# A 128-column clear on GpSimd behind each gather of the second layer of an edge-list attention kernel

## The chip, the cores and the metric

The kernel runs on one core of one Trainium2 chip. The metric is the time of one execution in device microseconds (us). The engines are TensorE (PE in the profile; PEld is its weight load), VectorE (DVE), ScalarE (ACT), GpSimd (POOL) and SyncE (SP), which issues the plain transfers.

## The reference

Two attention layers over one sparse graph of 2048 nodes with 256 features in 8 heads, each followed by a residual sum and a layer norm. The adjacency matrix `adj` is 2048 x 2048.

```python
# layer one: dot-product attention over the edges of adj
scores = einsum('hnd,hmd->hnm', q * SCALE, k); scores = where(adj > 0, scores, NEG_FILL)
x = layernorm(x + einsum('hnm,hmd->hnd', softmax(scores), v))
# layer two: additive attention over the same edges
h = (x @ W_w.T + W_b).reshape(N, 8, 32)
e = leaky_relu(s_src[:, None, :] + s_dst[None, :, :], 0.2); e = where(adj == 0, -1e9, e)
x = layernorm(x + elu(einsum('ijh,jhd->ihd', softmax(e, axis=1), h)))
```

## The kernel before

The kernel does not form the 2048 x 2048 scores. It lists the edges of the 16 tiles of 128 rows, packs them into 78 chunks of up to 128 edges, and works chunk by chunk. The tiles stand in seven groups (`GROUPS`) of 8, 16, 12, 16, 9, 11 and 6 chunks, so that the chunks (q) of group 0 are 0 to 7, of group 1 8 to 23, of group 2 24 to 35, of group 3 36 to 51, of group 4 52 to 60, of group 5 61 to 71 and of group 6 72 to 77.

For each chunk an indirect DMA issued by GpSimd (line 1079) gathers the rows at the far ends of its edges, one row to a partition, into a ring in SBUF: rows of `kv` in layer one, rows of `table` in layer two. `table` is what layer one leaves in memory: for each node its 264 projected values and 8 scores. The gathers of layer two can start only when all of it is stored and the last products of layer one are made.

In layer two a group then goes through these stages:
- `score`, VectorE, lines 1675 and 1679: it waits until all gathers of the group have landed (`arrived`), then adds the two parts of each edge's score.
- `turn`, TensorE, line 1414: three transposes; `scan`, VectorE, lines 1692 to 1697: the running maximum; `exp`, ScalarE, line 1234; `back`, TensorE, line 1421: the weights turned back, which counts `weight_turned`.
- `weigh`, VectorE, line 1726: the gathered rows times their weights, two chunks at a time; `sums`, TensorE, line 1447: each chunk's selection matrix times the weighed rows, in float32, added up in the bank `po` of the tile. The last matmul of some batches counts `sums_done`.
- for each tile `norm_a` (VectorE, `divide`, lines 1491 and 1493), which waits for `sums_done`, then `elu` (ScalarE), `norm_b` (VectorE), the norm (`refine`, `emit`) and the store of the tile by SyncE. `fill` (TensorE, line 1428) starts the bank of the next tile and waits until `norm_a` has read it.

GpSimd's part in layer two is the 78 gathers alone. Besides the start, a gather waits in two cases. Chunk q from 44 on waits until the ring's place is free (`weighted_ready`). And `plan.behind` keeps it from running too far ahead: the gathers of chunks 18, 34, 46, 62 and 71 wait until `back` of group 0, 1, 2, 3 and 4 is done (`weight_turned`).

The order of the work on every engine is not written out by hand. `all_stages` describes each stage by `put(engine, cost, rank, stage, *after, lag)`, and `Order.flat` walks through the stages with these costs, each time taking from those that could begin the one with the lowest rank; the rank is lowered by `FORESIGHT` (0.1) times the chain of costs that follows the stage. Every engine then issues its stages in that one order and waits at each for what it needs. So a cost in `put` is no work: it moves stages against each other. A gather stands there with 1.25 in both layers, and a lag of 2.5 to its landing.

Helper objects of class `Steps` order the work of one engine: `own.did(x)` counts x, and `own.wait()` waits until all that has been counted is done.

Of the kernel before, what the change touches and what calls it, by code (L numbers as in the profile page):

```python
# [14 lines left out]
P = 128  # L15
# [169 lines left out]
class Order:  # L185
# [8 lines left out]
    def put(self, engine, time, rank, stage, *after, lag=0.15, holds=None, frees=None):  # L194
        after = {a for a in after if a}
        if stage[0] in self.last:
            after.add(self.last[stage[0]])
        self.last[stage[0]] = stage
        self.stages[stage] = (engine, time, rank, after, lag, holds, frees)
# [57 lines left out]
def all_stages(plan):  # L257
# [3 lines left out]
    put = o.put  # L261
# [9 lines left out]
    def listed(q):  # L271
        g = plan.group_of_q(q)
        return ("find_big", (q - plan.q0[g]) // 4 * 4 + 3) if g == BIG_GROUP else ("find", g)
# [48 lines left out]
    def gather_stages(layer, g):  # L322
        for q in range(plan.q0[g], plan.q0[g] + plan.C[g]):
            after = [("weigh",) + where[plan.batch_of[layer, q - RING[layer]]]] if q >= RING[layer] else []
            if layer == 0:
                after += [listed(q), ("mean_v", 3) if q >= V_FIRST else None]
            else:
                after += [("store", NK - 1), ("weigh",) + where[len(where) // 2 - 1], ("back", 1, plan.behind(q) - 1) if plan.behind(q) else None]
            put("POOL", 1.25, 100 * layer + g, ("gather", layer, q), *after, lag=2.5)

    def edge_stages(layer, g):
        n, rank = layer * NG + g, 100 * layer + g
# [76 lines left out]
    for g in range(NG):  # L409
        list_stages(g)  # L410
        gather_stages(0, g)
        edge_stages(0, g)
# [13 lines left out]
    for g in range(NG):  # L426
        gather_stages(1, g)
        edge_stages(1, g)
# [322 lines left out]
def edge_pass(nc, block, x, adj, kv, w_nat, wT, w_b, a, out, table, needed, out_stored):  # L751
# [17 lines left out]
    with ExitStack() as ctx:  # L769
        def sb(name, shape, dt=F32):  # L770
            return ctx.enter_context(nc.sbuf_tensor(name, shape, dt))
# [102 lines left out]
        y_out = prod[:, 1, :].rearrange("p (i c) -> p i c", c=C)  # L874
        xts = [sb("e_xt", [P, C]), count0]
        norms = sb("e_norms", [P, 3, 4])
        total, neg_mean, squares = norms[:, 0, :], norms[:, 1, :], norms[:, 2, :]
        var_eps = sb("e_var_eps", [P, 4])
        minus_half = sb("e_minus_half", [P, 1])
# [19 lines left out]
        def s(name):  # L899
            if name not in S:  # L900
                S[name] = sem("e_" + name)
            return S[name]
# [30 lines left out]
        def landing(layer, q):  # L933
            return ring_loaded[q % RING[0] if layer == 0 else q % RING[1] // 2]
# [44 lines left out]
        def _(sp):  # L979
# [6 lines left out]
            def load_x(g):  # L986
                n, k0, _, _ = lens(g)
                t0 = GROUPS[g][0]
                sp.dma_start(xres[:, k0:k0 + n, :], x[t0 * P:(t0 + n) * P, :].rearrange("(t p) c -> p t c", p=P)).then_inc(x_loaded[g], 16)
# [40 lines left out]
        def _(pool):  # L1030
            own = Steps(pool, s("pool_step"))
# [32 lines left out]
            for stage in stages:  # L1064
                if stage[0] == "gather":
                    _, layer, q = stage
# [10 lines left out]
                    if layer and plan.behind(q) > plan.behind(q - 1):  # L1077
                        pool.wait_ge(s("weight_turned"), NG + plan.behind(q))
                    nc.gpsimd.indirect_dma_start(out=rings[layer][:, q % RING[layer], :], out_offset=None, in_=kv if layer == 0 else table,  # L1079
                                                 in_offset=bass.IndirectOffsetOnAxis(ap=col_i[:, q:q + 1], axis=0)).then_inc(landing(layer, q), 16)  # L1080
                elif stage[0] == "left_1":
                    g = stage[1]
                    n, k0, _, _ = lens(g)
# [5 lines left out]
                elif stage[0] == "left_2":  # L1089
                    g = stage[1]  # L1090
# [28 lines left out]
                elif stage[0] == "filled":  # L1119
                    g = stage[1]  # L1120
# [3 lines left out]
                elif stage[0] == "flags":  # L1124
                    g = stage[1]
# [26 lines left out]
                elif stage[0] == "spread":  # L1152
                    g = stage[1]
# [9 lines left out]
        def _(act):  # L1163
# [3 lines left out]
            for stage in stages:  # L1167
# [5 lines left out]
                elif stage[0] == "count":  # L1173
                    g = stage[1]
                    n, k0, _, _ = lens(g)
                    ks = slice(k0, k0 + n)
                    act.wait_ge(s("sgn_ready"), k0 + n)
                    own.did(nc.scalar.activation(half[:, ks], signs[:, ks], ACT.Copy, bias=-0.25, scale=0.5))
                    nc.scalar.activation(middle[:, ks], signs[:, ks], ACT.Copy, bias=float(BASE) + 0.5, scale=0.5).then_inc(s("counted"), 1)
                elif stage[0] == "check":  # L1180
                    g = stage[1]
                    n, k0, _, _ = lens(g)
                    K = KEEP[g]
                    act.wait_ge(s("kept_ready"), g + 1 - (g > BIG_GROUP))
# [602 lines left out]
def resnorm_gnn(nc, x, xT, adj, kv, kT, v, w_nat, wT, w_b, a, out, table, sdT_dram):  # L1787
    with nc.sbuf_tensor("needed", [1, 1], I32) as needed:
        with nc.semaphore("out_stored_even") as even, nc.semaphore("out_stored_odd") as odd:
            with nc.Block() as block:  # L1790
                seen = edge_pass(nc, block, x, adj, kv, w_nat, wT, w_b, a, out, table, needed[:], [even, odd])
                general_pass(nc, block, x, xT, adj, kT, v, wT, w_b, a, out, sdT_dram, needed[:], [even, odd], seen)
# [28 lines left out]
```

## Time and profile before

| | us |
|---|---|
| median of 3 runs | 424.2 (424.16 to 425.78) |
| the profiled execution, its own time | 424.03 |
| the profiled execution, span of its instructions | 422.3 |
| from the first gather of layer two to the end of the span | 160.4 |
| busy in the span: PE, DVE, ACT, POOL | 242.4, 302.8, 165.1, 214.8 |

The span runs from the first to the last instruction of the profile, and 1.7 us lie around it. Times of rows are us from the start of the span. In a row of a timeline the bracket at the end tells how long the engine was idle before the instruction and what ended that; "remote" means that the semaphore's update came more than 1.5 us after the end that the profile gives for the instruction that makes it, so that it is put to nobody; the ends of matmuls are modelled.

### The profile page before, as it was taken

Reading aid. Unit: us, or ns where it says so; the run is one execution under the profiler, and the core shown is the slowest. Engines: PE = TensorE matmul, PEld = TensorE weight load, DVE = VectorE, ACT = ScalarE, POOL = GpSimd, SP = SyncE. Lnnn points to the kernel's source line nnn. Section 1 sums busy time; section 2 is a strip of 40 time slices with the busy share of each in tenths; the row PEclk is TensorE's granted clock in tenths of the full one; section 3 lists DMA queues with packets and bytes.
Section 4 is the critical chain, followed back from the end, with each engine's and each line's share of the span. In section 5 each row is a group of like instructions: output and inputs, shape, how many; then the busy total and the mean of one; then the engine's idle time right before and its main releaser. Section 6 shows DMA issues by size and latency. Waiting matters only on the chain.

```text
span 422.3 us, 5130 instructions
## 1 busy us (share of the span) xinstructions
PE 242.4 (57%) x1238; PEld 169.8 (40%) x1238; DVE 302.8 (72%) x840; ACT 165.1 (39%) x466; POOL 214.8 (51%) x327
## 2 busy tenths in 40 slices
PE   0572654824596687887678679160237506295690
PEld 0452422613265465564455455040025304183460
DVE  2995989999999999999998759540154313577683
ACT  5412665242462655565435352000102104535546
POOL 7237754371757867617837212777617770073200
PEclk9995575776588689769899995557559656677897
DMA  8965747752877665305604201444304540143201
GB/s 298 337 193 153 250 150 241 262 154 90 302 257 222 234 250 154 102 28 141 167 25 105 74 29 34 110 111 115 106 15 109 136 115 21 50 103 83 79 25 56
DMA packets 24514, 57.91 MB, mean 137 GB/s; under 512 B 6592, under 2 KB 14912, under 8 KB 22432
## 3 DMA queue, kind: packets, MB, share of 16 engines
q0 software_dynamic: 10032, 31.77, 27.0%
q1 hardware_dynamic: 14448, 25.77, 17.4%
q8 instruction: 12, 0.20, 0.2%
q14 instruction: 22, 0.18, 0.1%
HBM read 53.20 MB, written 4.33 MB: 136 GB/s over the span
## 4 chain that ended last, share of the span: by engine, by line
DVE 22%; PE 14%; issue 10%; another core or an unknown queue 10%; ACT 3%; DVEq 1%; POOL 0%; ACTq 0%; POOLq 0%
PE e_po L1447 10%; DVE e_search L1713 3%; DVE e_raw L1523 2%; DVE e_weighted L1726 2%; DVE e_y L1493 2%; DVE e_prod L1652 2%; DVE e_left L1726 1%; DVE e_run L1694 1%; PE e_po L1428 1%; DVE e_run L1692 1%; DVE e_search L1508 1%; DVE e_rden L1491 1%; PE e_pj L1470 1%; DVE e_y L1749 1%
## 5 line engine op out<-in xcount | busy, mean ns | idle before, releaser
L1079 POOL DMA_INDIRECT e_ring<-in_kv,e_col_i x78 | 79.2, 1015 | 68.7 <-DVE e_col_i L1625 26.0
L1079 POOL DMA_INDIRECT e_ring<-table,e_col_i x78 | 74.1, 950 | 59.8 <-PE e_pl L1421 29.3
L1447 PE MATMUL e_po<-e_weighted,e_sel_edges 128*128 128x264 f32 x158 | 50.0, 457 | 9.5 <-DVE e_weighted L1726 6.6
L1428 PE MATMUL e_po<-e_mean_row,e_diagonal 128*128 128x264 f32 x64 | 25.3, 486 | 47.7 <-issue 33.4
L1491 DVE RECIPROCAL e_rden<-e_po 128x8 f32<-128x8 f32 x32 | 6.5, 204 | 58.5 <-remote 40.6
L1447 PEld LDWEIGHTS e_po<-e_weighted,e_sel_edges 128*128 128x128 f32 x158 | 33.0, 224 | 19.9 <-DVE e_weighted L1726 9.8
L1523 DVE MAX8 e_raw<-e_search 128x8 bf16<-128x512 bf16 (+2 forms) x56 | 38.7, 724 | 0.8
L1172 ACT ACTIVATE e_search<-e_search 128x2048 bf16<-128x2048 int32 x16 | 30.5, 1907 | 19.9 <-DVE e_raw L1523 12.1
L1394 PE MATMUL e_pq<-e_left,e_sel_rows 128*128 128x256 bf16 x156 | 34.0, 316 | 0.0
L1428 PEld LDWEIGHTS e_po<-e_mean_row,e_diagonal 128*128 128x128 f32 x64 | 12.4, 227 | 52.4 <-issue 51.6
L1447 PE MATMUL e_po<-e_left,e_search 128*128 128x264 f32 x84 | 30.8, 534 | 1.7 <-DVE e_left L1726 1.7
L1726 DVE TENSOR_TENSOR e_weighted<-e_ring,e_pc 128x528 f32<-128x528 f32 (+1 forms) x42 | 27.2, 677 | 3.0 <-PE e_pc L1421 2.0
L1652 DVE TENSOR_TENSOR e_prod<-e_pq,e_ring 128x512 f32<-128x512 f32 (+1 forms) x40 | 25.3, 669 | 2.1 <-remote 1.1
L1277 ACT ACTIVATE e_left<-e_y 128x256 f32<-128x256 f32 x16 | 6.6, 413 | 50.3 <-issue 39.3
L1394 PE MATMUL e_pq<-e_xres,e_sel_rows 128*128 128x256 bf16 x78 | 24.7, 317 | 2.4 <-DVE e_prod L1652 2.4
L1447 PEld LDWEIGHTS e_po<-e_left,e_search 128*128 128x128 f32 x84 | 22.5, 271 | 8.1 <-DVE e_left L1726 2.5
L1508 DVE TENSOR_TENSOR e_search<-e_search,e_code 128x2048 bf16<-128x2048 bf16 x16 | 19.9, 1241 | 6.8 <-ACT e_search L1172 6.7
L1662 DVE TENSOR_REDUCE e_score<-e_prod 128x32 f32<-128x1024 f32 (+3 forms) x21 | 24.0, 1144 | 0.7
L1195 ACT ACTIVATE e_diagonal<-e_ident,e_filled 128x128 f32<-128x128 f32 x32 | 12.6, 398 | 24.1 <-issue 16.8
L1394 PEld LDWEIGHTS e_pq<-e_left,e_sel_rows 128*128 128x128 bf16 x156 | 17.3, 111 | 5.6
L1414 PE MATMUL e_pc<-e_ident,e_score 128*64 128x128 f32 (+5 forms) x30 | 6.7, 345 | 22.0 <-DVE e_score L1662 11.3
L1447 PE MATMUL e_po<-e_weighted,e_search 128*128 128x264 f32 x44 | 16.6, 535 | 3.8 <-issue 2.2
(221 smaller groups left out, 588.3 us busy)
## 6 DMA issues: line engine op xcount, KB each, us to landing
e_search<-in_adj SPq DMA_DIRECT2D x16, 1024.0 KB
table<-e_hx SPq DMA_DIRECT2D x16, 136.0 KB
e_ring<-in_kv SPq DMA_DIRECT2D x1, 2112.0 KB, 13.1
out<-e_prod SPq DMA_DIRECT2D x16, 128.0 KB
e_ring<-in_kv,e_col_i POOLq DMA_INDIRECT x78
e_ring<-table,e_col_i POOLq DMA_INDIRECT x78
e_xres<-in_x SPq DMA_DIRECT2D x2, 512.0 KB, 5.9
e_xres<-in_x SPq DMA_DIRECT2D x3, 256.0 KB, 6.3
```

The costliest lines, as they stand in the source:

```text
L1079: nc.gpsimd.indirect_dma_start(out=rings[layer][:, q % RING[layer], :], out_offset=None, in_=kv if layer == 0 else table, in_offset=bass.I ...
L1172: nc.scalar.activation(vals[:, k % 2, :], adj_tile[:, k % 2, :], ACT.Sign, accum_out=signs[:, k:k + 1]).then_inc(s("sgn_ready"), 1)
L1195: nc.scalar.activation(diagonal[:, n % 3, :], ident[:], ACT.Copy, scale=filled[:, k:k + 1]).then_inc(s("diagonal_ready"), 1)
L1394: last = nc.tensor.matmul(pq[b % 2][:, j * C:(j + 1) * C], sel(q0 + c0 + j), upper(x_parts[part])[:, 0, :], start=(part == 0), stop=(part ...
L1428: nc.tensor.matmul(po[n % 2][:, 0:CV], diagonal[:, n % 3, :], mean_row[:], start=True, stop=False)
L1447: last = nc.tensor.matmul(po[n % 2][:, 0:CV], selection(layer, q, 1)[:, 0, :], weighted[plan.weighed_into(b)][:, j * CV:(j + 1) * CV], sta ...
L1508: st.did(v.tensor_tensor(tile_vals, tile_vals, code[:].bitcast(BF16), ALU.mult))
L1523: last = v.max(raw[:, i * TOP:(i + 1) * TOP], segs[:, i])
L1652: v.tensor_tensor(prod[:, i % 2, 0:m * C].rearrange("p (c k) -> p c k", c=m), pq[b % 2][:, 0:m * C].rearrange("p (c k) -> p c k", c=m), ri ...
L1662: ins = v.tensor_reduce(score[:, n % 2, 1 + c0:1 + c0 + m, :].rearrange("p c h -> p (c h)"), by_head(products), AX_X, ALU.add)
L1713: v.tensor_scalar(selection(1, q, 1)[:, 0, :], row_no[:], row_of[:, q:q + 1], None, ALU.is_equal).then_inc(s("chosen"), 1)
L1726: v.tensor_tensor(weighted[plan.weighed_into(b)][:, 0:m * CV].rearrange("p (c h d) -> p c h d", c=m, d=D1), rings[layer][:, at:at + m, lo: ...
```

## The change

Behind each gather of layer two GpSimd waits until its own last counted step is done and then clears a tile of 128 columns of float32 in all partitions, `e_spacing`, that nothing reads. The gather does not wait for the clear, and no other engine does. In the planner's description a gather of layer two costs 1.5 in place of 1.25; one of layer one stays at 1.25.

```diff
--- before.py
+++ after.py
@@ -326,7 +326,7 @@
                 after += [listed(q), ("mean_v", 3) if q >= V_FIRST else None]
             else:
                 after += [("store", NK - 1), ("weigh",) + where[len(where) // 2 - 1], ("back", 1, plan.behind(q) - 1) if plan.behind(q) else None]
-            put("POOL", 1.25, 100 * layer + g, ("gather", layer, q), *after, lag=2.5)
+            put("POOL", (1.25, 1.5)[layer], 100 * layer + g, ("gather", layer, q), *after, lag=2.5)
 
     def edge_stages(layer, g):
         n, rank = layer * NG + g, 100 * layer + g
@@ -874,6 +874,7 @@
         y_out = prod[:, 1, :].rearrange("p (i c) -> p i c", c=C)
         xts = [sb("e_xt", [P, C]), count0]
         norms = sb("e_norms", [P, 3, 4])
+        spacing = sb("e_spacing", [P, P])
         total, neg_mean, squares = norms[:, 0, :], norms[:, 1, :], norms[:, 2, :]
         var_eps = sb("e_var_eps", [P, 4])
         minus_half = sb("e_minus_half", [P, 1])
@@ -1078,6 +1079,9 @@
                         pool.wait_ge(s("weight_turned"), NG + plan.behind(q))
                     nc.gpsimd.indirect_dma_start(out=rings[layer][:, q % RING[layer], :], out_offset=None, in_=kv if layer == 0 else table,
                                                  in_offset=bass.IndirectOffsetOnAxis(ap=col_i[:, q:q + 1], axis=0)).then_inc(landing(layer, q), 16)
+                    if layer:
+                        own.wait()
+                        own.did(nc.gpsimd.memset(spacing[:], 0.0))
                 elif stage[0] == "left_1":
                     g = stage[1]
                     n, k0, _, _ = lens(g)
```

## Rows read from the trace of the kernel before

**Rows 1.** The page, part 5: the gathers of layer two

```profile
L1079 POOL DMA_INDIRECT e_ring<-table,e_col_i x78 | 74.1, 950 | 59.8 <-PE e_pl L1421 29.3
```

**Rows 2.** Windows: start:end, length, busy of PE, PEld, DVE, ACT, POOL, clock, DMA

```profile
261.90:422.30 160.40, 71.66 (x225) 50.67 (x224) 74.26 (x228) 45.55 (x133) 74.12 (x78) 0.68 0.31 82
...
369.10:380.20 11.10, 10.94 (x37) 8.87 (x38) 7.85 (x20) 3.92 (x13) 8.58 (x9) 0.72 0.39 100
...
394.30:422.30 28.00, 13.03 (x50) 8.95 (x48) 18.67 (x60) 16.59 (x48) 0.00 (x0) 0.83 0.14 45
```

**Rows 3.** Timeline of GpSimd: start, length (us), line, operation, count, idle before it

```profile
261.90 1.06 POOL L1079 DMA_INDIRECT e_ring<-table,e_col_i  x1 [1.59 <-issue]
...
263.26 0.95 POOL L1079 DMA_INDIRECT e_ring<-table,e_col_i  x1 [0.30 <-issue]
...
303.34 0.95 POOL L1079 DMA_INDIRECT e_ring<-table,e_col_i  x1 [0.30 <-issue]
...
313.24 0.95 POOL L1079 DMA_INDIRECT e_ring<-table,e_col_i  x1 [8.95 <-PE e_pl L1421]
...
315.36 0.94 POOL L1079 DMA_INDIRECT e_ring<-table,e_col_i  x1 [1.17 <-issue]
...
347.86 0.95 POOL L1079 DMA_INDIRECT e_ring<-table,e_col_i  x1 [0.30 <-issue]
...
369.17 0.94 POOL L1079 DMA_INDIRECT e_ring<-table,e_col_i  x1 [20.36 <-PE e_pl L1421]
...
393.31 0.95 POOL L1079 DMA_INDIRECT e_ring<-table,e_col_i  x1 [0.30 <-issue]
```

**Rows 4.** Timeline of all engines in the two long runs of gathers

```profile
284.15 1.05 PE L1447 MATMUL e_po<-e_left,e_search 128*128 128x264 f32 x4
...
300.72 0.21 DVE L1491 RECIPROCAL e_rden<-e_po 128x8 f32<-128x8 f32 x1 [19.35 <-remote]
...
304.39 0.90 PE L1414 MATMUL e_pl<-e_ident,e_score 128*128 128x128 f32 x3 [1.63 <-issue]
...
309.79 0.95 DVE L1692 TENSOR_TENSOR_SCAN e_run<-e_pens,e_pl 128x384 f32<-128x384 bf16 x1 [5.46 <-remote]
...
330.19 3.73 PE L1447 MATMUL e_po<-e_left,e_search 128*128 128x264 f32 x8
...
347.20 0.21 DVE L1491 RECIPROCAL e_rden<-e_po 128x8 f32<-128x8 f32 x1 [16.36 <-remote]
...
349.02 1.97 PE L1447 MATMUL e_po<-e_left,e_search 128*128 128x264 f32 x4
...
353.52 0.21 DVE L1491 RECIPROCAL e_rden<-e_po 128x8 f32<-128x8 f32 x1 [4.92 <-remote]
```

**Rows 5.** Timeline: the last gather of shorter runs, and VectorE after it

```profile
136.23 0.95 POOL L1079 DMA_INDIRECT e_ring<-in_kv,e_col_i  x1 [0.30 <-issue]
...
138.95 0.55 DVE L1692 TENSOR_TENSOR_SCAN e_run<-e_pens,e_pc 96x192 f32<-96x192 bf16 x1 [0.22 <-remote]
...
231.46 0.94 POOL L1079 DMA_INDIRECT e_ring<-in_kv,e_col_i  x1 [0.31 <-issue]
...
233.64 0.69 DVE L1652 TENSOR_TENSOR e_prod<-e_pq,e_ring 128x512 f32<-128x512 f32 x1 [1.14 <-remote]
...
382.13 0.21 DVE L1491 RECIPROCAL e_rden<-e_po 128x8 f32<-128x8 f32 x1 [2.95 <-PE e_po L1447]
```

**Rows 6.** Timeline of GpSimd at the start: clears of 128 columns

```profile
2.91 0.19 POOL L1034 MEMSET e_ident<- 128x128 f32 x1
...
3.05 0.19 POOL L1035 MEMSET e_shifted<- 128x128 f32 x1
```

**Rows 7.** Timeline: scores of groups one, two and six of layer two

```profile
303.72 0.29 DVE L1675 TENSOR_TENSOR e_score<-e_src,e_ring 128x128 f32<-128x128 f32 x1 [0.43 <-issue]
...
318.98 0.26 DVE L1675 TENSOR_TENSOR e_score<-e_src,e_ring 128x96 f32<-128x96 f32 x1 [1.15 <-DMA e_ring<-table,e_col_i]
...
401.96 0.21 DVE L1675 TENSOR_TENSOR e_score<-e_src,e_ring 128x48 f32<-128x48 f32 x1 [0.24 <-DVE e_shift L1764]
```

## The prediction, made before the changed kernel had run

> **What bounds the kernel now.** I read the page first, then the windows, then the timelines of layer two. Layer one is not touched but for the order of its stages, so the question is what sets the 160.4 us from its end to the end of the span. No engine is full there: VectorE is busy 74.26, TensorE 71.66, GpSimd 74.12 us [rows 2]. GpSimd does nothing but 78 gathers of 0.95 us, and it idles 59.8 us between them [rows 1]. In a run they start every 1.25 us (0.95 and 0.30 of issue) [rows 3], so all 78 would take 97.5 us; they take 132.4 us from the first start to the end of the last, since the run stops three times: before chunk 34 (8.95 us), 62 (20.36) and 71. At the long stops GpSimd waits for the weights of an earlier group [rows 3], and that group is late for another reason.
>
> It shows in the timeline of all engines [rows 4]. The matmuls that complete `sums_done` for the first tile end, by the profile, at 285.20. VectorE waits for that semaphore, nothing else runs, and it goes on at 300.72: 15.5 us late. The three transposes of group 1 end at 305.29, the scan starts at 309.79: 4.5 late. The sums of group 2 end at 333.92, the division starts at 347.20: 13.3 late. The last one, 350.99 to 353.52, is 2.5 late. The profile calls these waits remote. In sum 35.8 us, all on TensorE's completions, all in or just after a run of gathers. Short runs show the same, smaller [rows 5]: after 8 gathers VectorE gets its transposes 1.8 us after the last gather's end (137.18 to 138.95), after 5 1.2 us, after 9 1.9 us (380.2, the end of the second window of rows 2, to 382.13). After the run of 27 it is 4.7 us (348.81 to 353.52), after that of 34 5.5 us (304.29 to 309.79) [rows 3, 4]. These five lie on a line: 0.5 us and 0.145 us for each gather. I read it so: something that TensorE's completions share with the gathers takes about 1.25 + 0.145 = 1.40 us for a gather, and gathers come every 1.25 us, so it falls behind by 0.145 us with each and catches up when they stop. Inside a long run a completion can be held much longer than that line says (15.5 and 13.3 us); the line does not explain how long. What the shared thing is, no row tells.
>
> **The change, part by part.** The clear: 128 columns of float32 take 0.19 us on GpSimd, and two in a row start 0.14 us apart [rows 6]. Low bound of the new distance of two gathers: 1.25 + 0.14 = 1.39 us. High bound: a gather behind another kind of instruction took 1.06 us and not 0.95 (the one at 261.90) [rows 3]; 1.06 + 0.02 + 0.19 + 0.30 = 1.57 us. I take 1.50, nearer to the high one, since now each gather has a clear ahead of it. The Trainium skill (Perfetto Trace Analysis, GPSIMD Engine Instruction) calls a GpSimd instruction's span unreliable and wants start-to-start distances; by it the low bound would be the value, and the sum 394.6.
>
> The wait ahead of the clear (`own.wait`) is for the clear before, made over 1 us earlier: nothing. Behind it in GpSimd's queue stand only clears and gathers. The gather does not wait for the clear. No DMA and no queue of SP is added. Work of 78 x 0.25 = 19.5 us is thus put on GpSimd, wholly in its one line of gathers.
>
> What the 19.5 us do depends on the lateness. With 1.50 us between gathers against 1.40 us of service nothing piles up, so I take the lateness as gone, down to what a run of a few gathers shows. Then gather q starts at 261.9 + 1.5 q and a score follows its last gather by 3.6 us (chunk 35: 315.36 to 318.98 [rows 3, 7]). From a score to the weights there go 9.5 us in group 1 (303.72 to 313.24), 5.0 without the 4.5 late ones. So:
> - group 1: chunk 23 at 296.4, score 300.0, weights 305.0. Chunk 34, which waits for them, is due at 312.9: no stop.
> - group 3: chunk 51 at 338.4, score 342.0, weights 347. Chunk 62 is due at 354.9: no stop.
> - group 4: chunk 61 at 353.4, score 357.0, weights 362. Chunk 71 is due at 368.4: no stop.
> - last group: chunk 77 at 261.9 + 115.5 = 377.4, score 381.0.
>
> Before, that score was at 401.96 and the span ended 20.3 us later [rows 7, 2]. So the span ends at 401.3. That the engines keep up I take from their 74 us of work, now in 139. The profiled execution has 1.7 us around its span: 403.0, against its 424.03; the median is 0.17 above that. By terms: -28.8 and -7.0 of lateness that VectorE no longer waits, which is 35.8, less 14.8 that the slower gathers take back, is -21.0. With 1.39 us the last gather starts at 368.9: 394.6. With 1.57 us at 382.8: 408.4.
>
> The planner's 1.5: it moves stages of VectorE, TensorE and ScalarE in layer two against each other; gathers now come later in its model, so norms move ahead of scores. It adds no work. No row prices a norm that stands in a bad place, nor a good one; the nearest are the short waits of rows 5, at most 1.9 us, which I keep as the bound on either side, with 0 taken. In layer one nearly every stage leads to the gathers of layer two, so their ranks fall together: 0.
>
> **The rivals.**
> - Partly cured. Lateness that is halved still delays group 1 by less than the slack of 7.9 us, but group 2 and with it group 3 come 6.6 us later and chunk 62 waits; about 8 us of gain are lost: 411. For it: two completions were held far longer than the line says, so the line is not the whole of it.
> - Not cured. If lateness comes from a gather being under way and not from their rate, or if the clear slips into the 0.30 us of issue, the stops stay as they are: the clears of 33 gathers (8.3 us) fit the stop of 8.95, those of 27 the stop of 20.36, and the time is 424, up to 427 where one doesn't fit. The Trainium skill (SBUF — State Buffer, Who interferes with whom) says that a DMA never contends with a compute engine and that TensorE waits on no one. By that rule there is nothing here for a slower pace to cure. Rows 4 and 5 speak against it as a full account: the late completions stand only at runs of gathers.
> - Slower, one mechanism: a held completion is let go after a number of gathers, not after a time. In the first run it came 31 gathers in (261.90 to 300.72), in the second 25 (315.36 to 347.20). With 0.25 us more for each, VectorE's two long waits grow by 7.8 and 6.3 us, both straight on the path: 438. It decides as soon as the hold survives the new pace. Against it: the line of the five ends, which follows time.
>
> **How the numbers follow.** Cured 0.58, partly 0.16, not cured 0.14, slower 0.12. The predicted time is that of the first. The range has its ends of pace, 394.6 and 408.4 with 2 us for the order, the partial case and the uncured one: 391 to 427; outside lie the slower case and a few in a hundred beyond the lower end. A measurement here can tell about 0.5% (2.1 us). Faster: 0.58 + 0.16 = 0.74. Of the uncured case 0.09 is within 0.5% and 0.05 above; slower is 0.05 + 0.12 = 0.17. The likeliest case alone: 392 to 411.
>
> **What would show it.** Right: in GpSimd's timeline gathers about 1.5 us apart, 78 clears between them and no stop before chunks 34, 62 and 71; no remote wait of VectorE above 1.5 us at lines 1491 and 1692 in layer two; the score of the last group near 381. Wrong: gathers still 1.25 us apart; remote waits of over 5 us still there; or lateness gone and the time above 415, which would mean that VectorE or TensorE does not keep up, or that the new order puts a wait in their way.

## The result, and the profile after

The changed kernel takes 419.1 us (median of 10 runs, 415.8 to 422.8), the kernel before 424.2 in the same set (423.6 to 427.5): ratio 0.986, interval 0.982 to 0.989. The forecast was 403. So it became faster, as forecast, by 5.1 us and not by 21. The profiled execution took 418.67 us, its span is 417.0. The two were run again beside each other twice: 417.3 against 425.4 us, ratio 0.988 (0.980 to 0.997), and 420.5 against 421.2, ratio 1.003 (0.997 to 1.009). Over the three sets the gain is thus some 1%, and in the last it can't be told from nothing. Every ratio in this document is against the faster ones of the runs of the kernel before, whose runs spread by up to 17 us in a set; a comparison of the medians gives more.

The first thing that I looked for was the distance of the gathers. GpSimd's timeline of the changed kernel, at its start in layer two and around the middle:

```profile
start us, us, engine line op out<-in xcount [idle before <-releaser]
264.68 1.06 POOL L1080 DMA_INDIRECT e_ring<-table,e_col_i  x1 [1.57 <-issue]
265.74 0.29 POOL L1084 MEMSET e_spacing<- 128x128 f32 x1
266.19 0.95 POOL L1080 DMA_INDIRECT e_ring<-table,e_col_i  x1 [0.16 <-issue]
...
325.23 0.95 POOL L1080 DMA_INDIRECT e_ring<-table,e_col_i  x1 [0.17 <-issue]
326.18 0.22 POOL L1084 MEMSET e_spacing<- 128x128 f32 x1
326.56 0.95 POOL L1080 DMA_INDIRECT e_ring<-table,e_col_i  x1 [0.17 <-issue]
327.51 0.22 POOL L1084 MEMSET e_spacing<- 128x128 f32 x1
337.44 0.95 POOL L1080 DMA_INDIRECT e_ring<-table,e_col_i  x1 [9.70 <-PE e_pc L1425]
```

The first distance is 1.51 us, but it soon falls to 1.34: 0.95 of gather, 0.22 of clear, 0.17 of issue. Before, 0.30 us of issue stood behind each gather [rows 3]; the clear begins at the end of the gather, and the issue left behind it is 0.17, so 0.22 us of clear cost 0.09. With the clear, gathers are still closer than the 1.40 us at which, by the ends of the runs before, the lateness stops growing.

So lateness is still there. The timeline of all engines, from the sums whose matmuls end by the profile at 314.44 (312.50 and 1.94), VectorE alone behind them, and the windows of that stretch (in the windows: busy time of each engine, TensorE's granted clock, DMA share, GB/s):

```profile
312.50 1.94 PE L1451 MATMUL e_po<-e_weighted,e_search 128*128 128x264 f32 x8
...
330.16 0.21 DVE L1495 RECIPROCAL e_rden<-e_po 128x8 f32<-128x8 f32 x1 [21.09 <-remote]
330.40 0.42 DVE L1497 TENSOR_TENSOR e_y<-e_po,e_rden 128x256 f32<-128x256 f32 x1
331.82 0.43 DVE L1753 SCALAR_TENSOR_TENSOR e_y<-e_prod,e_y 128x256 f32<-128x256 f32 x1 [1.00 <-ACT e_prod L1284]
332.29 0.42 DVE L1488 SCALAR_TENSOR_TENSOR e_y<-e_y,e_xres 128x256 f32<-128x256 f32 x1
332.64 0.08 DVE L1488 DVE_READ_ACCUMULATOR e_y<-e_y,e_xres 128x1 f32 x1
332.95 0.26 DVE L1679 TENSOR_TENSOR e_score<-e_src,e_ring 128x96 f32<-128x96 f32 x1 [0.23 <-issue]
333.24 0.26 DVE L1683 SCALAR_TENSOR_TENSOR e_score<-e_score 128x96 f32<-128x96 f32 x1
334.47 0.55 DVE L1696 TENSOR_TENSOR_SCAN e_run<-e_pens,e_pc 96x192 f32<-96x192 bf16 x1 [0.97 <-PE e_pc L1418]
```

```profile
core 0: us, PE busy (x) PEld busy (x) DVE busy (x) ACT busy (x) POOL busy (x), PEclk, DMA share, GB/s
264.00:314.50 50.50, 22.14 (x70) 15.66 (x70) 22.17 (x70) 2.75 (x9) 43.86 (x74) 0.63 0.38 99
314.50:330.00 15.50, 0.00 (x0) 0.00 (x0) 0.00 (x0) 0.00 (x0) 10.58 (x19) 0.67 0.35 91
```

VectorE goes on at 330.16, 15.7 us late. For 15.5 us no engine but GpSimd does anything. Such a wait, for a completion whose matmuls have long ended by the profile, is called a hold below. Before there were two such stretches [rows 4]; here there is one, and two short ones of 2.1 and 2.0 us (the division at 349.11 and the scan at 359.13). The stop before chunk 34 (9 us [rows 3]) is gone, that before 62 shrank, but chunk 46 now waits 9.7 us. From the first gather to the end of the span it is 152.3 us, 160.4 before [rows 2]: 8.1 gained in layer two.

The other 2.8 us were lost ahead of it: the first gather starts at 264.68, before at 261.90. VectorE's first 217 us agree to 0.5 us. Windows 211 to 222 of both kernels, before first,

```profile
211.00:222.00 11.00, 8.57 (x61) 6.62 (x60) 10.04 (x31) 4.10 (x12) 4.03 (x15) 0.97 0.08 30
```

```profile
211.00:222.00 11.00, 9.47 (x45) 7.10 (x45) 7.62 (x19) 2.84 (x7) 3.02 (x11) 0.56 0.09 29
```

and in that stretch the twelve matmuls of one batch of sums, before and after:

```profile
215.66 2.94 PE L1447 MATMUL e_po<-e_weighted,e_sel_edges 128*128 128x264 f32 x12 [0.41 <-DVE e_weighted L1726]
```

```profile
216.55 4.86 PE L1451 MATMUL e_po<-e_weighted,e_sel_edges 128*128 128x264 f32 x12
```

The mean granted clock was 0.97 before and 0.56 after, so most of the stretch was at 2.4 GHz before and at 1.2 GHz after; the twelve matmuls took 2.94 us before and 4.86 after, and VectorE waited for them. In the 18 traces of this study, of all the kernels, the first gather of layer two starts between 261.9 and 265.0, and it goes with the clock of these 11 us: 261.9 to 262.1 where the granted clock is 0.97 or 0.98, 262.6 to 263.4 at 0.89 to 0.94, 263.9 to 265.0 at 0.55 to 0.86. The planner's order ahead of that gather is the same with 1.25 and with 1.5, and a kernel with clears (e8) is among the earliest, so nothing shows it to be an effect of the change. Yet all three traces of the changed kernel start it late (264.6 to 265.0), and why the clock falls in one kernel and not in another stays open.

### The profile page after: what moved, and what is told of

The parts are those of the page before. It is cut to its first block, busy times and chain, and to the rows that moved or that the text cites. A ratio compares the mean times of both kernels' runs of the same rounds, so it can differ in the third digit from the quotient of the medians.

```text
span 417.0 us, 5211 instructions
## 1 busy us (share of the span) xinstructions
PE 240.4 (58%) x1238; PEld 169.3 (41%) x1238; DVE 303.1 (73%) x840; ACT 164.6 (39%) x466; POOL 233.1 (56%) x405
## 4 chain that ended last, share of the span: by engine, by line
PE 17%; DVE 14%; issue 11%; another core or an unknown queue 6%; POOL 6%; DMA 2%; ACT 2%; DVEq 1%; POOLq 0%; ACTq 0%
PE e_po L1451 12%; POOL e_ring L1080 3%; DVE e_weighted L1730 2%; PE e_pj L1474 2%; DVE e_left L1730 1%; DVE e_run L1696 1%; DMA e_ring<-in_kv,e_col_i 1%; DVE e_y L1497 1%; DMA e_ring<-table,e_col_i 1%; DVE e_raw L1527 1%; DVE e_run L1698 1%; DVE e_y L1488 1%; DVE e_y L1753 1%; POOL e_rstd L1107 1%
## 5 line engine op out<-in xcount | busy, mean ns | idle before, releaser
L1080 POOL DMA_INDIRECT e_ring<-table,e_col_i x78 | 75.0, 962 | 31.7 <-PE e_pc L1425 15.0
L1451 PE MATMUL e_po<-e_weighted,e_sel_edges 128*128 128x264 f32 x158 | 52.4, 474 | 7.4 <-DVE e_weighted L1730 5.8
L1451 PEld LDWEIGHTS e_po<-e_weighted,e_sel_edges 128*128 128x128 f32 x158 | 34.3, 233 | 17.7 <-DVE e_weighted L1730 9.0
L1432 PE MATMUL e_po<-e_mean_row,e_diagonal 128*128 128x264 f32 x64 | 23.5, 455 | 29.1 <-DVE e_y L1497 18.2
L1176 ACT ACTIVATE e_search<-e_search 128x2048 bf16<-128x2048 int32 x16 | 30.5, 1907 | 20.3 <-DVE e_raw L1527 8.7
L1398 PE MATMUL e_pq<-e_left,e_sel_rows 128*128 128x256 bf16 x156 | 32.7, 307 | 0.0
L1451 PE MATMUL e_po<-e_left,e_search 128*128 128x264 f32 x84 | 28.3, 501 | 3.4 <-DVE e_left L1730 3.4
L1451 PEld LDWEIGHTS e_po<-e_left,e_search 128*128 128x128 f32 x84 | 21.2, 256 | 9.3 <-DVE e_left L1730 4.2
L1512 DVE TENSOR_TENSOR e_search<-e_search,e_code 128x2048 bf16<-128x2048 bf16 x16 | 19.9, 1241 | 6.7 <-ACT e_search L1176 6.6
L1238 ACT ACTIVATE e_weight_t<-e_shifted 128x128 f32<-128x128 f32 (+5 forms) x14 | 4.3, 309 | 42.5 <-issue 30.7
```

Of the source, the lines that this page charges most:

```text
L1176: nc.scalar.activation(vals[:, k % 2, :], adj_tile[:, k % 2, :], ACT.Sign, accum_out=signs[:, k:k + 1]).then_inc(s("sgn_ready"), 1)
L1398: last = nc.tensor.matmul(pq[b % 2][:, j * C:(j + 1) * C], sel(q0 + c0 + j), upper(x_parts[part])[:, 0, :], start=(part == 0), stop=(part ...
L1432: nc.tensor.matmul(po[n % 2][:, 0:CV], diagonal[:, n % 3, :], mean_row[:], start=True, stop=False)
L1451: last = nc.tensor.matmul(po[n % 2][:, 0:CV], selection(layer, q, 1)[:, 0, :], weighted[plan.weighed_into(b)][:, j * CV:(j + 1) * CV], sta ...
L1512: st.did(v.tensor_tensor(tile_vals, tile_vals, code[:].bitcast(BF16), ALU.mult))
```

## The experiments

Sixteen experiments in four sets, two of them the changed kernel again, each set on one chip with the kernel before beside it. The line numbers in a row are those of the kernel it comes from. A time is a median of the set's runs. "Old order" is the planner's 1.25 in layer two, "new order" its 1.5. Edits are excerpts, against the changed kernel, those of e11 and e16 against the kernel before.

**First set: the two parts apart, and wider clears** (before: 421.9 us).

```diff
 e1_plan_only: no clear
-                    if layer:
-                        own.wait()
-                        own.did(nc.gpsimd.memset(spacing[:], 0.0))
 e2_clear_only
-            put("POOL", (1.25, 1.5)[layer], 100 * layer + g, ("gather", layer, q), *after, lag=2.5)
+            put("POOL", 1.25, 100 * layer + g, ("gather", layer, q), *after, lag=2.5)
 e3_clear_384
-        spacing = sb("e_spacing", [P, P])
+        spacing = sb("e_spacing", [P, 3 * P])
 e4_clear_640
+        spacing = sb("e_spacing", [P, 4 * P])
```

> The planner's 1.5 alone, no clear. Both theories: gathers 1.25 us apart again, and the two long remote waits of VectorE on TensorE's completions (15.5 and 13.3 us before) are there, since nothing spaces the gathers. If the new order is worth nothing, 424 us, within 2 of it; if the gain of 5 us is the order's and not the clear's, 419. My theory (the clear does it): 422 to 426.

> The clear with the planner's old 1.25, so the order of before. My theory (the clear's spacing gives the gain): 417 to 421, gathers 1.34 us apart, one long remote wait of about 15 us or none. Rival (the order gives it): 424 or above, since the last gathers only come later.

> As the changed kernel, with the clear three times as wide: gathers about 1.50 us apart (1.34 and 256 columns at about 0.6 ns each). Theory of the rate (the shared thing takes about 1.40 us a gather, and 1.34 is still below it): no remote wait of VectorE above 2 us in layer two, no stop before chunks 46 and 62, first gather to the last 116 us, time 403 to 408. Rival (a completion is held for some other reason than the rate): one or two remote waits of 13 to 16 us stay, and the time is 419 to 430.

> The clear five times as wide: gathers about 1.65 to 1.75 us apart. Theory of the rate: no remote waits; the last gather starts 77 x 1.7 = 131 us after the first, and the end follows it by 26: 264 + 131 + 26 = 421, from 417 to 425, with GpSimd the bound from end to end. Rival (holds stay whatever the rate): 430 to 440 with remote waits of 13 to 16 us in the trace.

Measured: e1 420.8 us, ratio 1.010 (1.002 to 1.019); e2 410.4, 0.985 (0.977 to 0.992); e3 407.9, 0.978 (0.970 to 0.986); e4 415.6, 0.997 (0.992 to 1.002). The kernel of e4 cleared 512 columns, four times the change's and not five as its name and expectation say; a clear took 0.54 us and gathers stood 1.66 us apart.

The order alone gains nothing (e1, holds of before still there, in other places). In e3, 1.55 us apart, and in e4, no wait of VectorE in layer two is put down as remote, and no planned stop (34, 46, 62, 71) is taken. GpSimd's groups of e3:

```profile
line engine op names shapes xcount | busy us, mean ns | idle before us <-releasers
L1080 POOL DMA_INDIRECT e_ring<-table,e_col_i x78 | 75.3, 965 | 14.3 <-issue 13.8 <-DVE e_left L1730 0.3 <-DVE e_weighted L1730 0.2
L1084 POOL MEMSET e_spacing<- 128x384 f32 x78 | 34.1, 437 | 0.0
```

So it is a slower pace that takes the holds away. What surprised me was e2: 410.4 us with the same clears as the change, so the new order seemed to cost 8 us.

**Second set: the order, the threshold, the average** (before: 425.4 us).

```diff
 e5_again: the changed kernel itself
 e6_clear_384_old_order: 1.25 in the planner and [P, 3 * P]
 e7_clear_224_old_order: 1.25 in the planner and [P, 224]
 e8_every_eighth: 1.25 in the planner, [P, 3 * P], and
-                    if layer:
-                        own.wait()
-                        own.did(nc.gpsimd.memset(spacing[:], 0.0))
+                    if layer and q % 8 == 7:
+                        for _ in range(3):
+                            own.wait()
+                            own.did(nc.gpsimd.memset(spacing[:], 0.0))
```

> The changed kernel itself, beside the next three, so that the order of stages can be priced on one chip. Both theories: gathers 1.34 us apart, one remote wait of about 15 us, 419 us. It is the middle of two: the same clears in the old order gave 410.4 us in an earlier set, so if the new order costs 9 us here too, this one is 7 to 11 us above that; if that difference was the chip's, it is 410 to 412.

> 384 columns a clear (gathers 1.55 us apart, no held completion in the earlier run, 407.9 us with the new order), with the planner's 1.25. If the new order costs by itself: about 8 us less than the same with the new order, 399 to 402. If the order only matters through where a hold falls: 406 to 410, as with the new one, since no hold is left.

> 224 columns: a clear of 0.31 us (from 0.23 at 128 and 0.44 at 384), gathers 1.42 us apart, just above the 1.40 us of service that the ends of the runs give. Theory of the rate: no remote wait above 2 us, no stop of the gathers before chunks 46 and 62, the last gather 109 to 112 us after the first, 396 to 402 us. Rival (the hold fades with the pace and has no threshold near 1.40): a hold of some 8 us stays and the time is 405 or more.

> No clear after seven gathers, three clears of 384 columns after the eighth: 1.25 us apart in eights, and about 1.4 us more at the end of each, on average 1.43. Theory of the rate: an eight leaves 8 x 0.145 + 0.5 = 1.7 us of lateness and the pause of 1.4 us takes most of it away, so no completion is held above 2.5 us, and the time is 396 to 403. Rival (what helps is that something else stands between any two gathers): held completions of 13 to 16 us as before, and 415 or more.

Measured: e5 417.3 us; e6 409.3, ratio 0.969 (0.962 to 0.976); e7 408.1, 0.965 (0.957 to 0.972); e8 413.5, 0.976 (0.966 to 0.985). e6 is 409 and not 400: where nothing is held the old order gains nothing. e7 missed: at 1.42 us, just above 1.40, VectorE still waits for late completions, four times:

```profile
engine line waited for: us in total, times, longest us
DVE e_score L1679 <- DMA e_ring<-table,e_col_i: 22.9, 4, 8.5
DVE e_rden L1495 <- remote: 12.7, 4, 4.9
```

These delay group 4, and chunk 71 waits 6.9 us. e8 missed too: the longest wait is 9.1 us and not under 2.5, and chunk 62 waits 12.2 us. Its pauses came out smaller than expected: an eighth gather and the next stand 2.48 us apart, 1.23 more than without the clears, so the average is 1.40 us and not 1.43. It lies thus just below e7's 1.42, and the two do not show by themselves what an even pace is worth. That pauses do nothing is refuted (40.6 us of remote waits at line 1491 before, 19.9 in e8).

**Third set: presence, the best pace, bytes** (before: 417.7 us).

```diff
 e9_one_column:            [P, 1],   old order
 e10_clear_288_old_order:  [P, 288], old order
 e11_half_rows: no clear, old order; layer two alone, abridged
-                    out=rings[layer][:, q % RING[layer], :], in_=table
+                    out=rings[layer][:, q % RING[layer], 0:136], in_=table.rearrange("n (two c) -> (n two) c", two=2)
 e12_384_then_128: old order, [P, 3 * P]
-  nc.gpsimd.memset(spacing[:], 0.0)
+  nc.gpsimd.memset(spacing[:, 0:3 * P if q < 46 else P], 0.0)
```

> Old order; a clear of one column after each gather, so that something stands between any two gathers but costs almost no time: gathers 1.24 to 1.27 us apart. Theory of the rate: the lateness of before, completions held 13 to 16 us, 420 to 427 us. Rival (the clear itself breaks what holds the completions): no remote wait above 5 us, and about 395 us.

> 288 columns, old order: gathers 1.12 + 0.36 = 1.48 us apart, between 1.42 (two waits of 3.7 and 4.9 us left) and 1.55 (none). Theory of the rate: remote waits below 2 us, last gather 114 us after the first, 22 to its end: 263 + 1 + 114 + 22 + 2 = 402, from 400 to 405, the best of the evenly spaced ones. Rival (a floor that no longer hangs on the gathers): 407 to 409, as at 1.42 and 1.55.

> No clear, old order; each gather of layer two fetches half as many bytes a row (136 of 272 columns, from a view with rows of half the length, so the numbers gathered are not the reference's; the rest of a row in the ring is left from before). GpSimd's own time a gather should stay 0.95 us and the distance 1.25. If the 1.40 us of service are the bytes' (the data path of the DMA engines): no completion held above 2 us, about 390 to 400 us. If they are the row count's, or the issue's on GpSimd: the two holds of 13 to 16 us stay, 415 to 427 us.

> Old order; 384 columns after chunks 0 to 45 (1.55 us apart, no hold), 128 after 46 to 77 (1.34). Theory of the rate: 32 gathers at 1.34 leave at most 32 x 0.06 + 0.5 = 2.4 us of lateness, no hold of 13 us; the last gather at 263 + 71 + 41 to 43 = 376, the end 22 to 25 later, 400 to 404 us. Rival (short runs at 1.34 are held too, and chunk 62 or 71 waits): 405 to 409.

Measured: e9 421.0 us, ratio 1.016 (1.006 to 1.026); e10 404.1, 0.975 (0.968 to 0.982); e11 421.9, 1.016 (1.002 to 1.029); e12 413.4, 0.999 (0.995 to 1.003). e10 is the fastest so far, 13.6 us below the median of before in its set (by the ratio some 10), and its waits of GpSimd show why: the gathers run through from first to last.

```profile
engine line waited for: us in total, times, longest us
POOL e_ring L1080 <- issue: 14.1, 77, 1.6
POOL e_ring L1080 <- DVE e_weighted L1730: 0.2, 1, 0.2
```

e9 says that a clear as such cures nothing: gathers 1.25 us apart, VectorE idle 12.2 and 9.6 us (remote), and chunk 62 waits 15.2 us; only the stop before chunk 34 is shorter (2.6 us). Its GpSimd timeline has something new, clears that wait for the completion of the clear before them, whose row ended up to 2.5 us earlier:

```profile
303.50 0.95 POOL L1080 DMA_INDIRECT e_ring<-table,e_col_i  x1 [0.19 <-issue]
304.90 0.10 POOL L1084 MEMSET e_spacing<- 128x1 f32 x1 [0.45 <-issue]
305.14 0.95 POOL L1080 DMA_INDIRECT e_ring<-table,e_col_i  x1
307.69 0.10 POOL L1084 MEMSET e_spacing<- 128x1 f32 x1 [1.60 <-remote]
307.93 0.94 POOL L1080 DMA_INDIRECT e_ring<-table,e_col_i  x1
309.79 0.10 POOL L1084 MEMSET e_spacing<- 128x1 f32 x1 [0.92 <-remote]
```

From 305.24 to 307.69 it is 2.5 us, from 307.79 to 309.79 2.0. So GpSimd's own completions come late as well, at the end of a long run. e11 excludes the bytes; it leaves out half of each row, so its numbers are not the reference's. The window 262 to 300 of e11, and of the kernel before:

```profile
262.00:300.00 38.00, 11.97 (x38) 7.79 (x36) 14.21 (x57) 1.51 (x4) 27.89 (x30) 0.59 0.21 52
```

```profile
262.00:300.00 38.00, 9.60 (x32) 6.54 (x32) 12.34 (x49) 0.70 (x2) 28.86 (x31) 0.59 0.40 107
```

The DMA share is 0.21 in place of 0.40, and the holds (16.1 us of idle time and 8.9 at the next scan) are all there. e12 missed: 32 gathers at 1.34 us were enough to hold completions (VectorE idle 4.9 and 6.3 us, remote) and to make chunk 71 wait 6.0 us.

**Fourth set: the order on one chip, and the rows** (before: 421.2 us).

```diff
 e13_clear_only_again: as e2; e14_changed_again: the changed kernel
 e15_clear_288_new_order: [P, 288], the planner at 1.5
 e16_64_rows: no clear, old order; layer two alone, abridged
-                    out=rings[layer][:, q % RING[layer], :], ap=col_i[:, q:q + 1]
+                    out=rings[layer][0:64, q % RING[layer], :], ap=col_i[0:64, q:q + 1]
```

> The clear of 128 columns in the old order, side by side with the changed kernel (next). If the new order costs by itself at this pace: 408 to 412 us, 6 to 9 below the changed kernel. If the earlier difference was between chips or sets: within 2 us of it.

> The changed kernel, 415 to 420 us; one held completion of about 15 us, after which VectorE has group 2's score still to do, and the gathers start again 7 us after the hold ends, against 3.7 us in the old order.

> 288 columns with the planner's 1.5 (with its 1.25: 404.1 us, nothing held). If the order costs only through what stands behind a held completion: 402 to 406 us, since nothing is held. If the order costs by itself: 410 or more.

> No clear, old order; each gather of layer two fetches 64 of its 128 rows (the other partitions of the ring keep what was there). If rows, or what GpSimd writes for them, set the service: nothing is held above 2 us even if the gathers come at 1.25 us or closer, and the time is 385 to 400 us. If each gather costs its 1.40 us whatever is in it: held completions of 10 to 16 us stay, and they get longer if the gathers come closer.

Measured: e13 410.8 us (408.6 to 413.1), ratio 0.984 (0.977 to 0.991); e14 420.5 (414.9 to 422.4), 1.003 (0.997 to 1.009); e15 402.9, 0.967 (0.960 to 0.974); e16 423.1, 1.015 (1.005 to 1.025).

The order costs 9.7 us at 128 columns (e14 less e13) and nothing at 288 (e15 402.9, e10 404.1 in the set before). One part of the mechanism can be read off. The timeline of e13: GpSimd's first gather, VectorE behind the held completion, to compare with the changed kernel's above, and GpSimd's next gather:

```profile
263.03 1.06 POOL L1080 DMA_INDIRECT e_ring<-table,e_col_i  x1 [1.60 <-issue]
...
328.24 0.21 DVE L1495 RECIPROCAL e_rden<-e_po 128x8 f32<-128x8 f32 x1 [13.59 <-remote]
...
328.94 0.55 DVE L1696 TENSOR_TENSOR_SCAN e_run<-e_pens,e_pc 96x192 f32<-96x192 bf16 x1
...
331.92 0.95 POOL L1080 DMA_INDIRECT e_ring<-table,e_col_i  x1 [6.48 <-PE e_pc L1425]
```

In the old order group 2's score (line 1679) stood ahead of the division that is held, and only its scan is left behind it; chunk 46, which waits for group 2's weights, starts 3.7 us after the hold ends (328.24 to 331.92). In the new order a norm, the score and its transposes come behind the hold, and chunk 46 starts 7.3 us after it (330.16 to 337.44). That is 3.6 of the 9.7 us. The traces give places for more. The span of e13 is 411.5 us and that of the changed kernel 417.0: of these 5.5 us, 1.6 stand at the first gather (263.03 and 264.68), which is ahead of any difference in the order, 3.6 behind the hold, and from chunk 46 on the two stay 4.3 to 5.8 us apart. In e14's trace, of 420.6 us, chunk 71 waits 12.0 us behind another late completion (VectorE idle 6.3 us, remote) where e13 waits 3.8; that is the 3.6 us more than in the changed kernel's first trace. So the order costs by what stands behind a hold, and how much differs from trace to trace.

In e16 (it leaves out half the rows, so its numbers are not the reference's either) a gather of half the rows takes GpSimd 0.91 us, they stand 1.21 us apart, and the holds are there, 20.5 us of idle time the longest. So neither bytes nor rows set the service. What every gather kept in all these kernels is its count of 16 on its semaphore (`then_inc(landing(layer, q), 16)`); no run varied that, so that the semaphore's updates are what is slow stays an untested candidate.

The medians by width of the clear:

| clear, columns | gathers apart, us | old order, us | new order, us |
|---|---|---|---|
| none | 1.25 | before: 417.7 to 425.4 | 420.8 (e1) |
| 1 | 1.25 | 421.0 (e9) | |
| 128 | 1.34 | 410.4 (e2), 410.8 (e13) | changed kernel: 419.1, 417.3, 420.5 |
| 224 | 1.42 | 408.1 (e7) | |
| 288 | 1.47 | 404.1 (e10) | 402.9 (e15) |
| 384 | 1.55 | 409.3 (e6) | 407.9 (e3) |
| 512 | 1.66 | | 415.6 (e4) |

**The line of the run ends, tried on other kernels.** It said: a completion waiting at the end of a run of n gathers comes 0.5 us + n x (1.40 us less their distance) after the end of the last gather. The rows of three kernels: the last gather of a run and VectorE's next start, in e1, in e11 and in e16:

```profile
319.57 0.95 POOL L1080 DMA_INDIRECT e_ring<-table,e_col_i  x1 [0.30 <-issue]
...
327.28 0.21 DVE L1492 RECIPROCAL e_rden<-e_po 128x8 f32<-128x8 f32 x1 [18.30 <-remote]
```

```profile
304.72 0.94 POOL L1081 DMA_INDIRECT e_ring<-table,e_col_i  x1 [0.30 <-issue]
...
310.99 0.95 DVE L1697 TENSOR_TENSOR_SCAN e_run<-e_pens,e_pl 128x384 f32<-128x384 bf16 x1 [8.92 <-remote]
```

```profile
302.22 0.91 POOL L1081 DMA_INDIRECT e_ring<-table,e_col_i  x1 [0.30 <-issue]
...
309.79 0.95 DVE L1697 TENSOR_TENSOR_SCAN e_run<-e_pens,e_pl 128x384 f32<-128x384 bf16 x1 [5.46 <-remote]
```

| kernel | gathers in the run | distance, us | from the last gather's end, measured | by the line |
|---|---|---|---|---|
| e1 | 46 | 1.257 | 6.8 | 7.1 |
| e11, half the bytes | 34 | 1.256 | 5.3 | 5.4 |
| e16, half the rows | 34 | 1.217 | 6.7 | 6.7 |
| e13 | 46 | 1.352 | 3.4 | 2.7 |
| changed kernel | 46 | 1.375 | 2.6 | 1.7 |

The distance is the mean from the first start to the last. A line drawn through five ends of one kernel gives these of three others to 0.3 us, and is 0.7 and 0.9 us short for the two with clears (there the first gathers stand 1.4 to 1.5 us apart and later ones 1.34, so the mean makes the rest look slower than it was). These are the ends of first runs. Behind the second run of e11, 27 gathers 1.25 us apart, the line misses:

```profile
349.23 0.95 POOL L1081 DMA_INDIRECT e_ring<-table,e_col_i  x1 [0.30 <-issue]
...
351.77 0.21 DVE L1496 RECIPROCAL e_rden<-e_po 128x8 f32<-128x8 f32 x1 [7.72 <-remote]
```

The division comes 1.6 us after the last gather's end, by the line it would be 4.4. So the line fits most ends with a service of about 1.40 us for each gather, but it is no law: that there is such a service is inferred from it and from the pace at which the holds end, and not seen.

## Why the prediction was right or wrong

- **What bounds the kernel: borne out.** Late completions in runs of gathers, which make VectorE late, then the weights, then the gathers. Where they are gone the working of the forecast holds: in e10 the last gather starts at 379.0, and the 23.9 us that were to follow the last start (3.6 to its score and 20.3) give 402.9; the span is 402.7. In e3 383.5 and 23.9 give 407.4; the span is 405.5.
- **The distance of the gathers: wrong, and this is the step that failed.** Of the bounds 1.39 and 1.57 I took 1.50, "nearer to the high one, since now each gather has a clear ahead of it". Measured was 1.34, below both. My low bound added a clear's whole distance to 1.25; but the clear starts at the gather's end, inside what was 0.30 us of issue, and one clear of 0.22 us costs 0.09. The rival "not cured" had named just this, "or if the clear slips into the 0.30 us of issue", and I gave it 0.14. That this is the step shows in e15: with a distance of 1.47 us, near the 1.50, and the same planner's 1.5, no completion is held and the time is 402.9 us, where the forecast was 403.0. The Trainium skill (Perfetto Trace Analysis, GPSIMD Engine Instruction) wants start-to-start distances and not spans; the value that followed from it here, 1.39, was nearer to the measured 1.34 than mine, but above it too.
- **"With 1.50 against 1.40 nothing piles up": right as a rule, with the wrong distance put in.** 1.34 is under 1.40. Yet 1.40 is no sharp edge: at 1.42 waits of up to 4.9 us were left, at 1.47 none.
- **The planner's 1.5 at 0, within 2 us: wrong.** It costs 9.7 us at this pace. I priced it by short waits [rows 5]; where its price could be read, it was in what stands behind a hold of 15 us. In layer one its order is the same, as I said; the later start there goes with TensorE's clock.
- **Partly cured, 411 (0.16)** was the nearest of the rivals in its mechanism; by its number the uncured 424 lay nearer to the 419.1. It had the right reason, completions held far longer than the line says. Its working halved every lateness; in the run one hold went and one stayed whole (15.7 us), and the new order's price came on top.
- **Not cured, and the rule behind it.** e11 halved the DMA share and nothing came closer in time. The Trainium skill (SBUF — State Buffer, Who interferes with whom) says that DMA never contends with a compute engine. For the data moved e11 agrees: with a DMA share of 0.21 in place of 0.40 the holds stay. By that rule a slower pace had nothing to cure, and here the measurement decides: at 1.47 us the late completions are gone.
- **Slower, a hold let go after 25 to 31 gathers: refuted.** The hold that survived in the changed kernel ended only behind the run's 46th and last gather (327.51, and 330.16), and no completion is held in 78 gathers 1.47 or 1.55 us apart (e10, e15, e3, e6).
- The sum by its terms: 28.8 and 7.0 us of lateness were to go; 15.7 of it stayed in one hold and 4.1 in two short ones, and the order made more of it. The 14.8 us that slower gathers were to take back is read from no row: it is what was left between 35.8 and 21.0.
- **The stop that came was not in the list.** The working went through chunks 34, 62 and 71 and left out 46, which waits for group 2. It did not stop before, and in the changed kernel it waits 9.7 us, because the surviving hold fell ahead of group 2's weights.

What stays open: what it is that takes 1.40 us for a gather and that TensorE's and, in places, GpSimd's completions share; why inside a long run a completion is held for 13 to 16 us, far more than the line's 2 to 5; and why short runs at 1.34 us (e12) and an even 1.42 (e7) leave waits of 3 to 6 us that the line does not give.

## What to carry to other kernels

Price an instruction put into a gap by the gap that it leaves, not by its own duration: measure the distance of two starts in the nearest place where such a pair stands, and where none does, let the low bound begin at nothing. Where a threshold decides, as 1.40 us here, ask on which side of it each end of the range falls before choosing a middle; the cheap answer here was to try three widths, and in the new order 288 columns gave 403 us where 128 gave 419 and 512 gave 416. And a change of a planner's cost had no price of its own here: where nothing was held it was worth nothing (e10 and e15, e6 and e3), and at 128 columns it cost what then stood behind a long wait.

## What the runs showed that I had not expected

- A slower engine makes the kernel faster. The clear does no work at all, and with 27.9 us of it on GpSimd (78 of 0.358, e10) the kernel takes 13.6 us less by the medians of one set, and 2.5% less by the ratio.
- Gathers with half the bytes (DMA share 0.21 in place of 0.40) and with half the rows (0.91 us in place of 0.95 on GpSimd) hold completions as full ones do, and the ends of their first runs fit the same 1.40 us.
- In runs of gathers GpSimd's own completions come up to 2.5 us late too, not TensorE's alone; a wait of GpSimd on its last step then delays the next gather (1.2 us in all in the changed kernel, 4.4 put down as remote in e9).
- Where TensorE's clock was granted at 0.56 and not 0.97 for 11 us in layer one, everything after it came 2.8 us later, and over the 18 traces the start of layer two goes with that clock. Such differences, and where a hold falls, make single traces of this kernel scatter by 1%; only medians of sets can tell changes of that size.
